# Masked graph attention on one core: VectorE makes the next mask ahead of both lower parts instead of between them

## The chip, the core and the metric

The kernel runs on one core of a Trainium2 chip. A time is the device time of one execution in microseconds (us). The engines are TensorE (PE in the profile, PEld for its weight loads), VectorE (DVE), ScalarE (ACT), GpSimd (POOL) and SyncE (SP, which only issues transfers). Each works through its own list of instructions in order and waits on semaphores for the others.

## What is computed

For 4096 rows x and 4096 neighbours, with an adjacency matrix of 4096 x 4096 integers (about one entry in a thousand is set):

```python
h = jnp.maximum(_layernorm(x, axis=-1), 0.0)
neib_att = jnp.tanh(neigh @ Wn1 + bn1) @ Wn2 + bn2
value = neigh @ Wv + bv
x_att = jnp.tanh(h @ Wx1 + bx1) @ Wx2 + bx2
ws = x_att @ neib_att.T
ws = jax.nn.leaky_relu(ws, negative_slope=0.01)
ws = jnp.where(adj > 0, ws, NEG_BIG)
agg_neib = softmax(ws, axis=1) @ value
out = x + jnp.concatenate([h @ Wfx + bfx, agg_neib], axis=1)
```

## The kernel before, in words

A first phase (the function `neigh_step`, some 50 us) turns the neighbours into `neib` and the transposed rows for `value`. Then comes the main phase, in which every engine runs the same function `step(s, it)` for s = 0, 1, 2, ... The 4096 x 4096 scores are cut into 32 tiles of 128 rows, and each tile into 4 chunks of 1024 columns: 128 chunks, one for each step. Four tiles make a group of 512 rows, 16 steps long. Steps 39 to 70 and 71 to 102 are the two rounds of a loop on the chip, the others are written out; the order is the same in both.

In step s the engines do this, each in its own order:

- **PE** (line 920): `turn(s, 0)` transposes four 128 x 128 blocks of finished weights of the group before into the buffer `ps_turned[0]`; `score(s, ...)` makes the scores of chunk s in one of two halves of `ps_scores` (line 872 adds the mask through an identity matrix, for the left half of the chunk alone from step 19 on; line 873 adds the product of `neib` and `xs`); `product(s, -2)` does three matmuls (lines 915 to 917) on the block pair turned in the step before; `turn(s, 1)` fills `ps_turned[1]`; `product(s, -1)`. Behind these come small jobs for the next group of rows (lines 819, 826, 834, 842) or for the last one (line 932).
- **ACT** (line 503): `hi(s, 0)` copies `ps_turned[0]` to `pt_hi` (line 501), then the Relu pass over chunk s (line 524), `hi(s, 1)`, and in every odd step the exponential of two chunks (line 536).
- **POOL** (line 427): from step 19 on a pass over the right half of chunk s that adds the mask (line 433); it waits for the Relu pass of the same chunk. In every odd step the load of the next two chunks of adjacency (line 412) follows it, from a ring of four. Small sums for the output (lines 369, 376) and a Newton iteration (lines 387 to 404) come behind.
- **DVE** (line 670): the custom pass over chunk s - 1 (line 688), which adds the leaky part and takes the row maximum, and waits for POOL's pass over that chunk; `lo(s, 0)` (line 667), the lower part `ps_turned[0] - pt_hi`, which waits for ACT's `hi(s, 0)` and for the product that last read the buffer; `mask_of(s + 1)` (line 654), which turns 128 x 1024 adjacency entries into 0 or a large negative number; `lo(s, 1)`. Behind them come, in certain steps, the work for the next group: `x_stats` (line 558), `x_stack_high` and `x_stack_low` (612, 617), `x_left_out` (623), `x_normalise` (606), the last sums (742).

What ties the steps together: PE's `turn(s + 1, 0)` waits for `lo(s, 0)`, since that empties `ps_turned[0]`; `score(s + 1)` waits for `mask_of(s + 1)` and for the custom pass of chunk s - 1; DVE's custom pass waits for POOL. The mask ring has two buffers. Below, the step of a mask, a lower part or a custom pass is that of DVE's list.

In the first 19 steps (s below `POOL_MASKS`) the mask is made at the head of the step, and this is so before and after.

Of the kernel before, what the change touches and what calls it, by code (L numbers as in the profile page):

```python
# [88 lines left out]
def build(nc, x, adj, neigh, wx1, bx1, wx2, bx2, wn1, bn1, wn2, bn2, wv, bv, wfx, bfx, out):  # L89
    assert LOOP_START + LOOPS * PERIOD <= STEPS - ADJ_RING  # L90
    with ExitStack() as ctx:
# [148 lines left out]
        def x_due(s, stage):  # L240

            e = (s - stage) // GSTEPS + 1
            return e if (s - stage) % GSTEPS == 0 and 1 <= e < GROUPS else 0

        def x_bank(e):

            return pa[:, (e + 1) % 2, :] if e else ps[:, 1, 0:BANK]

        def value_due(s):

            v = (s - V_START) // V_STRIDE
            return v if (s - V_START) % V_STRIDE == 0 and 0 <= v < NEIGH_GROUPS else None
# [6 lines left out]
        def chunk_of(s):  # L259

            return s // GSTEPS % 2, s // CHUNKS % TILES, s % CHUNKS
# [289 lines left out]
        def _(dve):  # L551
            def x_stats(e, i, rows_of_x=x_rows):
                if rows_of_x is x_rows:
                    dve.wait_ge(x_rows_in, 16 * (e + 1))
                else:
                    dve.wait_ge(x_ahead_in, 16)
                wait(dve, aggr_done, e)
                dve.bn_stats(stats[:, i, :], rows_of_x[:, i, :]).then_inc(stats_done, 1)
# [10 lines left out]
            def att_high(par, q):  # L569
                dve.wait_ge(second_done, q + 1)  # L570
                dve.tensor_scalar(neib[:, bass.ds(q * GROUP, GROUP)], ps_att[par], b2[:, 0:1], None,
                                  ALU.add).then_inc(att_hi, 1)

            def att_low(par, q):
                dve.wait_ge(att_hi, q + 1)
                for p in (D_HID, 3 * D_HID):
                    part = neib[p:p + D_HID, bass.ds(q * GROUP, GROUP)]
                    last = dve.scalar_tensor_tensor(part, ps_att[par][p:p + D_HID, :], b2[p:p + D_HID, 0:1],
                                                    part.bitcast(FP32), ALU.add, ALU.subtract)
                last.then_inc(att_out, 1)  # L580
# [44 lines left out]
            def value_low(v):  # L625
                dve.wait_ge(v_hi_done, v + 1)
                dve.tensor_tensor(v_halves(v, v_lo), ps_value[:, v % 2], v_halves(v, v_hi).bitcast(FP32),
                                  ALU.subtract).then_inc(v_lo_done, 1)
# [17 lines left out]
            def mask_of(n, it):  # L646

                k = n + PERIOD * it
                dve.wait_ge(adj_ready[n % ADJ_RING // LOAD], 16 * (n // ADJ_RING + 1) + 16 * PERIOD // ADJ_RING * it)
                if n >= 2:  # L650
                    dve.wait_ge(scored, k - 1)
                if n - 2 >= POOL_MASKS:
                    dve.wait_ge(masked, k - 1 - POOL_MASKS)
                dve.tensor_scalar(mask[:, n % 2, :], adj_in[:, n % ADJ_RING, :], 0.0, MASKED, ALU.is_le,  # L654
                                  ALU.mult).then_inc(mask_done, 1)

            def lo(s, u, it):
                b = s - BACK_LAG
                if not 0 <= b < STEPS:
                    return  # L660
                j = 2 * b + u + 2 * PERIOD * it
                dve.wait_ge(hi_done, j + 1)
                if b == 0:
                    dve.wait_ge(second_done, NEIGH_GROUPS)
                if 2 * b + u >= 2:
                    dve.wait_ge(block_used, j - 1)
                dve.tensor_tensor(pt_lo[:, u], pt[:, u], pt_hi[:, (2 * b + u) % HI_RING].bitcast(FP32),  # L667
                                  ALU.subtract).then_inc(lo_done, 1)

            def step(s, it):  # L670
                if s < POOL_MASKS:
                    mask_of(s + 1, it)
                n = s - 1
                if 0 <= n < STEPS:

                    parity, tile, c = chunk_of(n)
                    k = n + PERIOD * it
                    cols = scores[:, parity * TILES + tile, c * CHUNK:(c + 1) * CHUNK]
                    dve.wait_ge(risen, k + 1)
                    if n >= POOL_MASKS:  # L680
                        dve.wait_ge(masked, k + 1 - POOL_MASKS)
                    if c:
                        dve.wait_ge(leaked, k)
                    start = top[:, tile % 2, c - 1:c] if c else -3.0e38
                    if c == 0 and n >= 2 * CHUNKS:
                        dve.wait_ge(top_done, n // CHUNKS - 1 + 2 * TILES * it)
                    dve.sem_inc(joined, 1)
                    dve.tensor_tensor_reduce(cols, ps[:, n % 2], cols, SLOPE, start, ALU.add, ALU.max,  # L688
                                             top[:, tile % 2, c:c + 1]).then_inc(leaked, 1)
                lo(s, 0, it)  # L690
                if POOL_MASKS <= s < STEPS - 1:
                    mask_of(s + 1, it)
                if value_due(s - 2) is not None:
                    value_low(value_due(s - 2))
                if s == 1:
                    att_high(1, NEIGH_GROUPS - 1)
                    att_low(1, NEIGH_GROUPS - 1)
                lo(s, 1, it)
                if 0 <= n < STEPS and n % CHUNKS == CHUNKS - 1:
                    dve.wait_ge(leaked, n + 1 + PERIOD * it)  # L700
                    if n >= 2 * CHUNKS:

                        dve.wait_ge(exp_done, (n // CHUNKS - 1) * HALVES + 2 * TILES * HALVES * it)
                    dve.tensor_scalar(neg_top[:, n // CHUNKS % 2, :], top[:, n // CHUNKS % 2, CHUNKS - 1:CHUNKS],
                                      -1.0, None, ALU.mult).then_inc(top_done, 1)
                for i in range(TILES):
                    if e := x_due(s, X_STATS + i):
                        x_stats(e + 2 * it, i)
                    if e := x_due(s, X_NORM[i]):
                        x_normalise(e + 2 * it, i)  # L710
                if e := x_due(s, X_AGGR):
                    x_aggr(e + 2 * it)
                if e := x_due(s, X_STACK):
                    x_stack_high(e + 2 * it, e % 2, x_bank(e))
                if e := x_due(s, X_STACK + 1):
                    x_stack_low(e + 2 * it, e % 2, x_bank(e))
                if s == 1:
                    x_left_out(0, pa[:, 0, :])
                if e := x_due(s, X_LEFT):
                    x_left_out(e + 2 * it, x_bank(e))  # L720
                b = s - SUM_LAG
                if b >= 0 and b % GSTEPS == 0 and b // GSTEPS < GROUPS:
                    g = b // GSTEPS + 2 * it
                    parity = b // GSTEPS % 2
                    dve.wait_ge(exp_done, (g + 1) * TILES * HALVES)
                    if b:
                        dve.wait_ge(sums_done, g)
                    dve.reduce_sum(row_sum[:, :], sums[:, parity], axis=AX.X).then_inc(row_sum_done, 1)
                    dve.wait_ge(row_sum_done, g + 1)
                    if b:  # L730
                        dve.wait_ge(right_done, g)
                    dve.reciprocal(inv_sum[:, parity, :], row_sum[:, :]).then_inc(sums_done, 1)
                b = s - FIN_LAG
                if b >= 0 and b % GSTEPS < 2 and b // GSTEPS < GROUPS:
                    g = b // GSTEPS + 2 * it
                    parity = b // GSTEPS % 2
                    if b % GSTEPS == 0:
                        dve.wait_ge(agg_turned, g + 1)
                        dve.wait_ge(sums_done, g + 1)
                        dve.wait_ge(right_summed, 2 * (g + 1))  # L740
                    for i in range(b % GSTEPS * TILES // 2, (b % GSTEPS + 1) * TILES // 2):
                        last = dve.scalar_tensor_tensor(
                            x_right[:, i, :], pa[:, parity, i * P:(i + 1) * P], inv_sum[:, parity, i:i + 1],
                            x_right[:, i, :], ALU.mult, ALU.add)
                    if b % GSTEPS == 1:
                        last.then_inc(right_done, 1)

            encode(dve, neigh_step)
            main(dve, step)

        @block.tensor
# [224 lines left out]
```

## Time and profile before

| | us |
|---|---|
| median of 3 runs | 558.13 |
| the runs | 557.27 to 559.64 |
| the profiled execution | 560.0 |
| its span in the trace | 558.3 |

| engine | busy, us | share of the span |
|---|---|---|
| PE | 506.4 | 91% |
| DVE | 479.9 | 86% |
| ACT | 433.3 | 78% |
| POOL | 211.7 | 38% |

The profile comes from one execution; 1.7 us of its 560.0 lie outside the span of the trace. A busy time counts the time in which an instruction of the engine runs, waiting excluded. Matmuls overlap each other, so a step's length on PE is better read from where its first transposition starts to where the next step's starts.

### The profile page before, as it was taken

The page shows a single profiled execution, that of the slowest core. Times are in us where ns is not written, and L with a number is a line of the kernel's source. Part 1 is how long each engine was busy: PE and PEld are TensorE (multiplying, and loading weights), DVE is VectorE, ACT ScalarE, POOL GpSimd, SP SyncE. Part 2 cuts the span into 40 slices and gives each one's busy share as a digit, 9 for nine tenths or more (in the row PEclk, how much of TensorE's full clock was granted, in tenths as well). Part 3 has the DMA queues.
Part 4 walks back from the last instruction along what each step waited for, and adds up shares of the span by engine and source line. Part 5 has one row for each costly group of instructions (what it writes and reads, how often), then busy time and mean ns, then how long its engine had stood idle before and what let it go on. Part 6 is the DMA issues. An engine that isn't in the chain of part 4 may idle for free. (4 is left out here: it accounts for less than half of the span.)

```text
span 558.3 us, 9763 instructions
## 1 busy us (share of the span) xinstructions
PE 506.4 (91%) x2759; PEld 378.2 (68%) x2759; DVE 479.9 (86%) x883; ACT 433.3 (78%) x585; POOL 211.7 (38%) x325
## 2 busy tenths in 40 slices
PE   5797889699999999999997999999999999998996
PEld 4454656476777667676875677766777687776784
DVE  2669887999999999999997999989998999996654
ACT  2564488798888888888887888888888889897653
POOL 1401113245534654455432663455445534350100
PEclk8899799999999999999999999999999999999999
DMA  7852774554356544664356444654465445530100
GB/s 200 190 173 38 129 144 80 110 108 82 60 86 125 112 75 76 131 134 77 58 106 142 75 69 80 128 100 76 75 129 99 71 62 98 113 56 1 38 2 19
DMA packets 38012, 51.96 MB, mean 93 GB/s; under 512 B 3920, under 2 KB 29776, under 8 KB 37968
## 3 DMA queue, kind: packets, MB, share of 16 engines
q0 software_dynamic: 9216, 33.56, 37.0%
q1 hardware_dynamic: 28752, 17.90, 11.0%
q8 instruction: 17, 0.28, 0.2%
q14 instruction: 27, 0.22, 0.1%
HBM read 80.81 MB, written 4.19 MB: 152 GB/s over the span
## 5 line engine op out<-in xcount | busy, mean ns | idle before, releaser
L433 POOL TENSOR_TENSOR scores<-scores,mask 128x512 f32<-128x512 f32 x109 | 129.8, 1191 | 207.2 <-ACT scores L524 207.2
L667 DVE TENSOR_TENSOR pt_lo<-ps_turned,pt_hi 128x512 fp32r<-128x512 f32 x256 | 175.1, 685 | 30.6 <-PE ps_product L917 14.5
L501 ACT ACTIVATE pt_hi<-ps_turned 128x512 fp32r<-128x512 f32 x256 | 152.6, 597 | 58.4 <-PE ps_turned L896 53.2
L896 PE MATMUL ps_turned<-ident,scores 128*128 128x128 f32 x1024 | 158.2, 277 | 14.3 <-DVE pt_lo L667 13.9
L896 PEld LDWEIGHTS ps_turned<-ident,scores 128*128 128x128 f32 x1024 | 119.2, 140 | 64.8 <-DVE pt_lo L667 35.7
L524 ACT ACTIVATE scores<-ps_scores 128x1024 f32<-128x1024 f32 x128 | 131.2, 1025 | 32.0 <-PE ps_scores L873 29.5
L688 DVE CUSTOM_DVE_ANT_0 scores<-ps_scores,scores,top 128x1024 f32<-128x1024 f32 x96 | 122.3, 1274 | 8.6 <-POOL scores L433 4.4
L536 ACT ACTIVATE scores<-scores,neg_top 128x2048 f32<-128x2048 f32 x64 | 127.8, 1997 | 0.0
L915 PE MATMUL ps_product<-pt_hi,v_hi 128*128 128x512 f32 x256 | 113.1, 442 | 0.1
L873 PE MATMUL ps_scores<-neib,xs 128*128 128x512 f32 x256 | 109.8, 506 | 0.0
L917 PE MATMUL ps_product<-pt_lo,v_hi 128*128 128x512 f32 x256 | 101.3, 396 | 0.0
L916 PE MATMUL ps_product<-pt_hi,v_lo 128*128 128x512 f32 x256 | 100.7, 393 | 0.0
L654 DVE TENSOR_SCALAR mask<-adj_in 128x1024 bf16<-128x1024 bf16 x128 | 89.4, 699 | 4.5 <-DMA adj_in<-in_adj 3.5
L872 PE MATMUL ps_scores<-mask,ident_bf 128*128 128x512 bf16 x147 | 57.3, 390 | 18.7 <-DVE mask L654 12.2
L917 PEld LDWEIGHTS ps_product<-pt_lo,v_hi 128*128 128x128 f32 x256 | 48.1, 188 | 11.1
L873 PEld LDWEIGHTS ps_scores<-neib,xs 128*128 128x128 f32 x256 | 49.8, 195 | 3.7
L915 PEld LDWEIGHTS ps_product<-pt_hi,v_hi 128*128 128x128 f32 x256 | 48.4, 189 | 5.3 <-DVE pt_lo L667 0.7
L916 PEld LDWEIGHTS ps_product<-pt_hi,v_lo 128*128 128x128 f32 x256 | 48.6, 190 | 4.6
L412 POOL DMA_DIRECT2D adj_in<-in_adj x64 | 36.9, 577 | 35.7 <-DVE mask L654 35.6
L688 DVE CUSTOM_DVE_ANT_0 scores<-ps_scores,scores 128x1024 f32<-128x1024 f32 x32 | 39.1, 1222 | 6.6 <-ACT scores L524 2.2
L872 PEld LDWEIGHTS ps_scores<-mask,ident_bf 128*128 128x128 bf16 x147 | 14.4, 98 | 33.9 <-DVE mask L654 18.9
L376 POOL TENSOR_TENSOR x_right<-x_right,b_v 128x256 f32<-128x256 f32 x16 | 11.8, 741 | 23.4 <-DMA x_right<-in_x 23.2
(76 smaller groups left out, 393.7 us busy)
## 6 DMA issues: line engine op xcount, KB each, us to landing
adj_in<-in_adj POOLq DMA_DIRECT2D x64, 512.0 KB, 5.5
scores<-in_L_gnn_neigh SPq DMA_DIRECT2D x8, 512.0 KB, 4.2
x_rows<-in_x SPq DMA_DIRECT2D x8, 512.0 KB, 6.9
x_left<-in_x SPq DMA_DIRECT2D x8, 256.0 KB, 5.7
x_right<-in_x SPq DMA_DIRECT2D x8, 256.0 KB, 2.8
out_h<-x_left SPq DMA_DIRECT2D x8, 256.0 KB, 2.3
out_h<-x_right SPq DMA_DIRECT2D x8, 256.0 KB, 4.9
scores<-in_x SPq DMA_DIRECT2D x1, 512.0 KB, 4.7
```

The source lines that it names most:

```text
L433: pool.tensor_tensor(half, half, mask[:, s % 2, BANK:CHUNK], ALU.add).then_inc(masked, 1)
L501: act.activation(pt_hi[:, (2 * b + u) % HI_RING], pt[:, u], ACT.Copy).then_inc(hi_done, 1)
L524: act.activation(scores[:, parity * TILES + tile, c * CHUNK:(c + 1) * CHUNK], ps[:, s % 2], ACT.Relu, scale=RISE).then_inc(risen, 1)
L536: act.activation(cols, cols, ACT.Exp, bias=neg_top[:, tile % 2, :], accum_out=sums[:, parity, tile, c // 2:c // 2 + 1]).then_inc(exp_done, 1)
L654: dve.tensor_scalar(mask[:, n % 2, :], adj_in[:, n % ADJ_RING, :], 0.0, MASKED, ALU.is_le, ALU.mult).then_inc(mask_done, 1)
L667: dve.tensor_tensor(pt_lo[:, u], pt[:, u], pt_hi[:, (2 * b + u) % HI_RING].bitcast(FP32), ALU.subtract).then_inc(lo_done, 1)
L688: dve.tensor_tensor_reduce(cols, ps[:, n % 2], cols, SLOPE, start, ALU.add, ALU.max, top[:, tile % 2, c:c + 1]).then_inc(leaked, 1)
L873: last = pe.matmul(ps[:, s % 2, half], xs[:, parity, tile * P:(tile + 1) * P], neib[:, c * CHUNK + h * BANK:c * CHUNK + (h + 1) * BANK], s ...
L896: last = pe.transpose(pt[:, u, i * P:(i + 1) * P], scores[:, parity * TILES + i, n * P:(n + 1) * P], ident[:, :])
L915: pe.matmul(acc, v_hi[:, n, :], pt_hi[:, b2_ % HI_RING, :], start=n == 0, stop=False)
L916: pe.matmul(acc, v_lo[:, n, :], pt_hi[:, b2_ % HI_RING, :], start=False, stop=False)
L917: pe.matmul(acc, v_hi[:, n, :], pt_lo[:, b2_ % 2, :], start=False, stop=n == BLOCKS - 1).then_inc(block_used, 1)
```

## The change

The call of `mask_of(s + 1, it)` stands ahead of `lo(s, 0, it)` instead of behind it:

```diff
-                lo(s, 0, it)
                 if POOL_MASKS <= s < STEPS - 1:
                     mask_of(s + 1, it)
+                lo(s, 0, it)
                 if value_due(s - 2) is not None:
                     value_low(value_due(s - 2))
```

The lists of PE, ACT, POOL and SP are the same as before. On DVE, here in the written-out steps around a step that ends with `x_left_out` (L623), it stood before (L688 is the custom pass with its read-out, L667 a lower part, L654 the mask):

```order
L688 ISA scores,top<-ps_scores,scores,top 128x1024 [waits leaked,risen,masked]
L688 ISA top 128x1
L667 TENSOR_TENSOR pt_lo<-ps_turned,pt_hi 128x512 [waits block_used,hi_done]
L654 TENSOR_SCALAR mask<-adj_in 128x1024 [waits masked,scored,adj_ready1]
L667 TENSOR_TENSOR pt_lo<-ps_turned,pt_hi 128x512 [waits block_used,hi_done]
L623 TENSOR_TENSOR x_left<-ps_product,x_left 128x512 [waits x_wide,x_summed]
L688 ISA scores,top<-ps_scores,scores,top 128x1024 [waits leaked,risen,masked]
```

and now, in the step that ends with `x_left_out` and the one behind it:

```order
L654 TENSOR_SCALAR mask<-adj_in 128x1024 [waits masked,scored,adj_ready1]
L667 TENSOR_TENSOR pt_lo<-ps_turned,pt_hi 128x512 [waits block_used,hi_done] x2
L623 TENSOR_TENSOR x_left<-ps_product,x_left 128x512 [waits x_wide,x_summed]
L688 ISA scores,top<-ps_scores,scores,top 128x1024 [waits leaked,risen,masked]
L688 ISA top 128x1
L654 TENSOR_SCALAR mask<-adj_in 128x1024 [waits masked,scored,adj_ready0]
L667 TENSOR_TENSOR pt_lo<-ps_turned,pt_hi 128x512 [waits block_used,hi_done] x2
```

The mask has moved ahead of the first lower part, behind the custom pass, and the two lower parts now follow each other. No instruction is added or removed, and each keeps the semaphores that it waits for: the mask waits for the adjacency load (`adj_ready`), for the scores two steps back (`scored`) and for POOL's pass that last read its buffer (`masked`).

## Rows read from the trace of the kernel before

**Rows 1.** The page: span, and busy time of each engine.

```profile
span 558.3 us, 9763 instructions
PE 506.4 (91%) x2759; PEld 378.2 (68%) x2759; DVE 479.9 (86%) x883; ACT 433.3 (78%) x585; POOL 211.7 (38%) x325
```

**Rows 2.** Groups by line, 107.72 to 502.4 us: busy, mean ns of one | idle before.

```profile
L667 DVE TENSOR_TENSOR pt_lo<-ps_turned,pt_hi 128x512 fp32r<-128x512 f32 x214 | 146.4, 684 | 12.1 <-ACT pt_hi L501 9.6
...
L654 DVE TENSOR_SCALAR mask<-adj_in 128x1024 bf16<-128x1024 bf16 x107 | 79.0, 738 | 1.1 <-DMA adj_in<-in_adj 1.1
```

**Rows 3.** Timeline, 301 to 308 us: start, us, engine, line, operation.

```profile
301.01 0.42 DVE L654 TENSOR_SCALAR mask<-adj_in 128x1024 bf16<-128x1024 bf16 x1
301.94 1.28 DVE L688 CUSTOM_DVE_ANT_0 scores<-ps_scores,scores,top 128x1024 f32<-128x1024 f32 x1
...
303.28 0.69 DVE L667 TENSOR_TENSOR pt_lo<-ps_turned,pt_hi 128x512 fp32r<-128x512 f32 x1
...
303.63 1.15 POOL L433 TENSOR_TENSOR scores<-scores,mask 128x512 f32<-128x512 f32 x1 [4.83 <-ACT scores L524]
...
303.88 1.18 DVE L654 TENSOR_SCALAR mask<-adj_in 128x1024 bf16<-128x1024 bf16 x1
...
304.79 0.66 PE L896 MATMUL ps_turned<-ident,scores 128*128 128x128 f32 x4
...
307.26 1.16 POOL L433 TENSOR_TENSOR scores<-scores,mask 128x512 f32<-128x512 f32 x1 [2.48 <-ACT scores L524]
```

**Rows 4.** Timeline, PE, 453.8 to 457.3 us: one step without a wait.

```profile
453.85 0.60 PE L896 MATMUL ps_turned<-ident,scores 128*128 128x128 f32 x4
...
456.80 0.60 PE L842 MATMUL ps_product<-w_fx,x_rows_t 128*128 128x128 f32 x4
457.24 0.60 PE L896 MATMUL ps_turned<-ident,scores 128*128 128x128 f32 x4
```

**Rows 5.** Busy time by stretch: stretch, its length, busy us (instructions) of PE, PEld, DVE, ACT, POOL, clock.

```profile
199.00:232.74 33.74, 31.57 (x178) 24.59 (x177) 32.95 (x64) 28.45 (x38) 16.39 (x28) 1.00 0.45 80
232.74:258.44 25.70, 25.17 (x138) 18.26 (x137) 23.76 (x45) 22.39 (x33) 12.81 (x14) 1.00 0.64 123
479.57:502.40 22.83, 22.18 (x123) 17.19 (x122) 20.70 (x39) 21.55 (x31) 10.60 (x11) 1.00 0.43 73
```

**Rows 6.** The mask alone (line 654), first and last of these stretches: DVE busy, clock.

```profile
199.00:232.74 33.74, 7.02 (x9) 1.00 0.45 80
...
479.57:502.40 22.83, 3.68 (x7) 1.00 0.43 73
```

**Rows 7.** Waits of PEld, 199.00 to 232.74 us: total, times, longest.

```profile
PEld ps_turned L896 <- DVE pt_lo L667: 2.9, 5, 0.8
PEld ps_scores L872 <- DVE mask L654: 1.8, 4, 0.9
```

**Rows 8.** Timeline, DVE and POOL, 199 to 224 us: custom passes and POOL's next passes.

```profile
199.00 1.23 DVE L688 CUSTOM_DVE_ANT_0 scores<-ps_scores,scores 128x1024 f32<-128x1024 f32 x1
...
200.28 1.17 POOL L433 TENSOR_TENSOR scores<-scores,mask 128x512 f32<-128x512 f32 x1 [1.56 <-ACT scores L524]
...
222.22 1.27 DVE L688 CUSTOM_DVE_ANT_0 scores<-ps_scores,scores,top 128x1024 f32<-128x1024 f32 x1
223.23 1.16 POOL L433 TENSOR_TENSOR scores<-scores,mask 128x512 f32<-128x512 f32 x1 [2.42 <-ACT scores L524]
```

**Rows 9.** Timeline, 311.3 to 311.4 us: a mask and a POOL pass that start together.

```profile
311.35 0.41 DVE L654 TENSOR_SCALAR mask<-adj_in 128x1024 bf16<-128x1024 bf16 x1
311.36 1.42 POOL L433 TENSOR_TENSOR scores<-scores,mask 128x512 f32<-128x512 f32 x1 [1.66 <-ACT scores L524]
```

**Rows 10.** Line 412, the adjacency loads: from issue to landing.

```profile
DMA to landing us min/median/max: 5.2/5.5/8.2
```

**Rows 11.** Timeline, 485 to 491.5 us: an adjacency load and the first mask from it.

```profile
485.15 0.57 POOL L412 DMA_DIRECT2D adj_in<-in_adj  x1
...
491.30 0.64 DVE L654 TENSOR_SCALAR mask<-adj_in 128x1024 bf16<-128x1024 bf16 x1
```

## Prediction

> **What bounds the kernel now.** I read the page first: in a span of 558.3 us PE is busy 91%, DVE 86% [rows 1]. Neither share names the bound, so I took the groups by line over the steps in which the change acts, custom pass 19 at 107.72 us to the last but one at 502.4. A mask takes 738 ns on average there, more than a lower part with its 684 [rows 2]. The timeline says why. A mask that runs alone takes 0.42 us (301.01). One that starts while POOL's pass of line 433 is under way ends 0.28 behind that pass: POOL 303.63 + 1.15 = 304.78, mask 303.88 + 1.18 = 305.06 [rows 3]. I call this a collision. Against 0.42 each, 107 masks carry (738 - 420) x 107 = 34 us of it, all DVE time. It delays `lo(s, 1)`, the next custom pass, and PE's scores, which wait for the mask.
>
> Where does PE pay for it? A step of PE without a wait lasts 457.24 - 453.85 = 3.39 us with a small job of four matmuls, and 0.44 less without it (457.24 - 456.80), so 2.95 [rows 4]. The 16 steps of a group of rows fall into two kinds:
>
> - Nine in which DVE has much extra work (stacks, `x_left_out`, `x_normalise`, last sums). In 199.00 to 232.74 us DVE is busy 32.95 of 33.74 [rows 5]. Seven of PE's nine steps carry a small job, so PE alone would need 7 x 3.39 + 2 x 2.95 = 29.6; it waits 2.9 for a lower part and 1.8 for a mask [rows 7]. DVE sets the pace here. Six such stretches lie in the span.
> - Seven in which PE has the extra work (lines 819, 826, 834). In 232.74 to 258.44 PE is busy 25.17 of 25.70 [rows 5], and DVE's waiting costs almost nothing.
>
> The last dozen steps, without extra work, are a third kind: PE 22.18, DVE 20.70, ACT 21.55 busy of 22.83 [rows 5], nearly even.
>
> **The change, part by part.** Nothing is added or taken away; the mask takes the place of the first lower part (303.28 instead of 303.88 in [rows 3]), 0.6 us earlier, and that lower part starts 0.42 later. The instruction behind a custom pass can start about 1.2 us after the pass began, just as it ends (1.28 and 1.27 long in [rows 3, 8], with a little overlap).
>
> *Collisions in the nine steps.* Their masks take 7.02 us [rows 6], 7.02 - 9 x 0.42 = 3.24 more than alone. What stays of that depends on where POOL's next pass begins. On today's timeline it lies between 0.6 and 2 behind the custom pass: 1.28 in the first of the nine (199.00 to 200.28), 1.01 in the seventh (222.22 to 223.23) [rows 8]. In three of nine it is under 1.2, so that a mask moved there would still collide. That of the seventh would start at about 223.45 and end 0.28 behind 223.23 + 1.16 = 224.39, so after 1.22 us, 0.8 too long. Three of these are 2.4 at the most; the other two have less of the pass left, and I take 1.8. Saved: 3.24 - 1.8 = 1.4 per stretch, bounds 0.8 and 3.24. PE has room for all of it (33.74 - 29.6 = 4.1). Six stretches: **8.4 us**, bounds 5 and 19.
>
> *The lower part 0.42 later* is what PE's `turn(s + 1, 0)` waits for. In the seven steps it costs nothing: the lower part ends at 303.28 + 0.69 = 303.97 and the transposition starts at 304.79 [rows 3], 0.82 of cover. In the nine steps it replaces a wait for the mask, since the scores come 0.5 behind that transposition. If the cover went, 0.42 a step would be paid.
>
> *The last steps.* Masks there take 3.68 for seven, 0.74 above 0.42 each [rows 6], so at most 0.7 to gain. Against it, a mask that starts just ahead of POOL's pass holds that pass up: 1.42 us for one that starts with a mask, 1.16 alone [rows 9, 3], so 0.26. In these steps DVE waits for POOL, and a pass held up in each of six pairs of steps costs 6 x 0.26 = 1.6. I take 1.0 lost. The Trainium skill (SBUF, section "Who interferes with whom") speaks against the change here: VectorE and GpSimd share a port pair, and whichever instruction comes first keeps it whole, so that the other blocks fully. By that the pass would be held 0.41, the whole mask, and the loss would be 2.5; the row shows 0.26, and I go by the row.
>
> *The adjacency load.* The mask also waits for its load, and both lower parts now stand behind that wait. One load is issued at 485.15 and its mask starts at 491.30 [rows 11], 6.15 later; 0.6 earlier is 5.55, and the median landing is 5.5, the longest 8.2 [rows 10]. So about every second load will just be waited for, by tenths, most of it under the 0.82 of cover. I take 0.4 lost; the bounds are 0 and, if a wait of 0.3 reached PE at every second of the 107 masks, 16.
>
> Sum: 8.4 - 1.0 - 0.4 = 7.0 us. Against the profiled execution, 560.0 - 7.0 = 553.0. That execution is 1.9 above the median of the runs, so I forecast **551.0 us**, 1.3% less than 558.1. About 0.5% (2.8 us) is what a measurement of this kernel can tell from no change.
>
> **The rivals.**
>
> *All masks come clear.* POOL's pass starts 2.47 behind the transposition of its step (304.79 to 307.26 [rows 3]), and that follows the lower part, which now ends about 1.2 + 0.42 + 0.69 = 2.3 behind the custom pass. So the pass begins at least 4.8 behind one custom pass, and the next mask starts 1.2 behind the next custom pass: they meet only where DVE's step is longer than 3.6 us. Without collisions the nine steps average (33.74 - 3.24) / 9 = 3.39. That speaks for it; against it, some of the nine are longer than the average. It gives 6 x 3.24 - 1.4 = 18 us: 540.
>
> *The waiting only changes its place.* Collisions that stay as many as now, or loads that land later than 6 us, take up what is saved; the masks' excess stays near 34 us, or a wait for the load appears ahead of line 654. For it: the margin of 0.05 to the load, the three of nine. Against: DVE has waited for a load once in these 107 masks, for 1.1 us [rows 2]. It gives 557, give or take 2.
>
> *Collisions on the path to PE: slower.* A collision now delays both lower parts, and so the transposition, which it did not touch before. In the seven steps it is 0.8 + 0.42 against a cover of 0.82, so 0.4 for PE; with three a stretch and six stretches 7.2 us. In the last steps there is no cover: six times 0.8, 4.8 us. In the nine, every second mask colliding is 4.5 x 0.8 = 3.6 instead of 3.24, six times 0.4, 2.2 us. Together 14.2; if half of it occurs, 7 us, so 567 against the profiled execution and 565 as a median. It decides where POOL's pass begins within 1.2 us behind the custom pass. For it: a collision lengthens DVE's step to over 3.6, the condition for the next. Against: it also delays the transposition, and with it POOL's next pass, by as much.
>
> That the change does not do what it says is ruled out by the order shown above.
>
> **How the numbers follow.** All masks clear 0.18, the forecast 0.40, no change 0.20, slower 0.22. The range takes in the forecast, no change, the better part of the first and half of the last, and leaves out about 0.2: 541 to 564. Under 555.3 lie the first and nearly all of the second, 0.55; above 560.9 the last, 0.22; between them 0.23.
>
> **What would show it.** Right: the mean of line 654 falls from 738 to about 550 ns or less, the nine steps shorten to about 32.3 us with PE's waits for lower part and mask together under 4.0 there, the seven stay near 25.7, and line 433's mean rises a little above its 1.16. The forecast is wrong in the first term if the mean falls and the nine steps keep their length, in the cover if the wait of line 896 for line 667 grows in the seven, and in the last term if line 654 waits more than about 5 us for its loads.

## The result, and the profile after

The change makes the kernel slower: a median of 560.32 us over 35 runs (555.48 to 567.84) against 554.89 for the kernel before over 35 runs beside them, ratio 1.0078, 95% interval 1.0056 to 1.010. The ratio leaves out six runs of the changed kernel that lay over 1.5% above its fastest; the medians of all runs differ by 1.0%. Forecast were 551.0 us and a gain. The three runs ahead of the prediction, with a median of 558.13, lay in the upper part of the 552.36 to 559.64 that the kernel before spans.

The page of the profiled execution after (560.0 us, like that of before):

```profile
span 558.3 us, 9763 instructions
PE 497.4 (89%) x2759; PEld 379.0 (68%) x2759; DVE 463.3 (83%) x883; ACT 438.9 (79%) x585; POOL 210.4 (38%) x325
```

The spans are equal, and say nothing: all that lies ahead of custom pass 18 (counted from 0), which the change does not touch, happened to be 6.6 us shorter here. The change acts from that pass on. From there to custom pass 126 it takes 405.6 us (96.89 to 502.46), and 398.9 before (103.50 to 502.36). So 6.7 us were lost, although DVE is busy 16.6 us less over the span [rows 1].

The groups by line in this stretch, 96.9 to 502.46 us (busy, mean ns of one | idle before, and what ended it):

```profile
L667 DVE TENSOR_TENSOR pt_lo<-ps_turned,pt_hi 128x512 fp32r<-128x512 f32 x216 | 145.1, 685 | 34.3 <-ACT pt_hi L501 20.6 <-PE ps_product L917 12.1
L896 PE MATMUL ps_turned<-ident,scores 128*128 128x128 f32 x865 | 134.7, 278 | 33.6 <-DVE pt_lo L667 33.2
...
L654 DVE TENSOR_SCALAR mask<-adj_in 128x1024 bf16<-128x1024 bf16 x108 | 59.7, 553 | 4.6 <-DMA adj_in<-in_adj 4.6
```

The mean of a mask fell from 738 to 553 ns [rows 2], as forecast. But the idle time of DVE ahead of a lower part rose from 12.1 us to 34.3, and PE stands 33.2 us ahead of a transposition, waiting for a lower part. Over the whole span this wait is 34.9 us; on the page of before it was 13.9:

```profile
L896 PE MATMUL ps_turned<-ident,scores 128*128 128x128 f32 x1024 | 158.2, 277 | 14.3 <-DVE pt_lo L667 13.9
```

In return PE's wait for a mask (line 872) fell from 12.2 us to 2.5 over the span.

The stretches that answer to [rows 5], the nine steps, the seven and the last (length, then busy of PE, PEld, DVE, ACT, POOL):

```profile
195.56:229.00 33.44, 30.25 (x176) 24.45 (x175) 31.63 (x63) 29.17 (x39) 16.27 (x28) 1.00 0.45 82
229.00:255.25 26.25, 25.40 (x140) 18.83 (x139) 22.69 (x45) 22.64 (x31) 12.63 (x14) 1.00 0.60 119
478.02:502.46 24.44, 22.77 (x126) 17.75 (x125) 21.15 (x39) 21.67 (x30) 10.59 (x11) 1.00 0.41 72
```

The mask alone in the first and the last of them, to be read beside [rows 6]:

```profile
195.56:229.00 33.44, 5.42 (x9) 1.00 0.45 82
...
478.02:502.46 24.44, 3.84 (x7) 1.00 0.41 72
```

And the wait of PEld (PE's weight loads) in the nine steps, for [rows 7]:

```profile
PEld ps_turned L896 <- DVE pt_lo L667: 5.0, 5, 1.8
```

In the nine steps DVE got what was forecast: masks of 5.42 us instead of 7.02, DVE busy 31.63 instead of 32.95. The stretch became only 0.30 us shorter, 33.44 against 33.74. PEld no longer waits for a mask (1.8 before), but 5.0 for a lower part instead of 2.9; of PE itself, these waits were 0.9 and 1.2 before, and are 0 and 3.2 now. The seven steps became 0.55 longer, the last ones 1.61.

One collision, in the timeline, shows how. The columns are start, duration, engine, line, operation; the lines of other engines are left out:

```profile
349.30 1.22 DVE L688 CUSTOM_DVE_ANT_0 scores<-ps_scores,scores 128x1024 f32<-128x1024 f32 x1
349.49 0.60 PE L896 MATMUL ps_turned<-ident,scores 128*128 128x128 f32 x4
350.10 1.16 POOL L433 TENSOR_TENSOR scores<-scores,mask 128x512 f32<-128x512 f32 x1 [1.26 <-ACT scores L524]
350.44 0.09 DVE L688 DVE_READ_ACCUMULATOR2_ANT top<- 128x1 f32 x1
350.44 1.11 DVE L654 TENSOR_SCALAR mask<-adj_in 128x1024 bf16<-128x1024 bf16 x1
...
351.46 1.27 DVE L667 TENSOR_TENSOR pt_lo<-ps_turned,pt_hi 128x512 fp32r<-128x512 f32 x2
...
352.20 0.66 PE L896 MATMUL ps_turned<-ident,scores 128*128 128x128 f32 x4 [1.41 <-DVE pt_lo L667]
```

POOL's pass began at 350.10, the mask at 350.44; it ended 0.29 behind the pass. Only then came the lower part, and PE's transposition, which could have started at about 350.8 (352.20 less 1.41), stood 1.41 us. PE's step, from the start of its first transposition at 347.67 to 352.20, lasted 4.5 us, where 3.4 is usual there. In the kernel before the mask of the same chunk collided too and took 0.57 us, but behind the first lower part: PE waited 0.31 for that.

```profile
350.86 1.23 DVE L688 CUSTOM_DVE_ANT_0 scores<-ps_scores,scores 128x1024 f32<-128x1024 f32 x1
...
351.74 1.16 POOL L433 TENSOR_TENSOR scores<-scores,mask 128x512 f32<-128x512 f32 x1 [1.16 <-ACT scores L524]
...
352.01 0.69 DVE L667 TENSOR_TENSOR pt_lo<-ps_turned,pt_hi 128x512 fp32r<-128x512 f32 x1
352.62 0.57 DVE L654 TENSOR_SCALAR mask<-adj_in 128x1024 bf16<-128x1024 bf16 x1
352.75 0.65 PE L896 MATMUL ps_turned<-ident,scores 128*128 128x128 f32 x4 [0.31 <-DVE pt_lo L667]
```

The lower part ended 1.84 us behind the start of its custom pass there, and 2.85 behind it in the new order, where a clean mask (one of 0.42 us) ahead of it makes it about 2.2. So 0.4 of the 1.0 us comes from the mask's place, and 0.6 from the collision.

The two timelines can be summed over steps 20 to 127, a step being the time from PE's first transposition to that of the next step. Before, 65 masks took over 0.5 us; a wait of PE for the lower part followed in 20 of these steps, never over 0.41, 6.6 us in all. After, it is 18 masks, and PE waited in every one of these steps, 0.85 to 1.41, 20.4 us in all. These 18 steps became 12.2 us longer. Two steps whose mask came late only because it waited for its load (1.50 and 2.11) became 3.6 longer. The other 88 became 9.3 shorter. So DVE time was gained, and the few collisions left took more than that away. This is one execution of each kernel; a delay can carry over from one step to the next, so the shares are rough.

### The profile page after: what moved, and what is told of

The parts are those of the page before. It is cut to its first block and busy times, and to the rows that moved or that the text cites. A ratio compares the mean times of both kernels' runs of the same rounds, so it can differ in the third digit from the quotient of the medians.

```text
span 558.3 us, 9763 instructions
## 1 busy us (share of the span) xinstructions
PE 497.4 (89%) x2759; PEld 379.0 (68%) x2759; DVE 463.3 (83%) x883; ACT 438.9 (79%) x585; POOL 210.4 (38%) x325
## 5 line engine op out<-in xcount | busy, mean ns | idle before, releaser
L667 DVE TENSOR_TENSOR pt_lo<-ps_turned,pt_hi 128x512 fp32r<-128x512 f32 x256 | 172.5, 686 | 52.7 <-PE ps_product L917 26.5
L896 PE MATMUL ps_turned<-ident,scores 128*128 128x128 f32 x1024 | 158.9, 278 | 35.4 <-DVE pt_lo L667 34.9
L688 DVE CUSTOM_DVE_ANT_0 scores<-ps_scores,scores,top 128x1024 f32<-128x1024 f32 x96 | 122.5, 1276 | 7.0 <-issue 4.8
L654 DVE TENSOR_SCALAR mask<-adj_in 128x1024 bf16<-128x1024 bf16 x128 | 68.8, 538 | 8.4 <-DMA adj_in<-in_adj 8.3
L688 DVE CUSTOM_DVE_ANT_0 scores<-ps_scores,scores 128x1024 f32<-128x1024 f32 x32 | 39.1, 1220 | 2.8 <-ACT scores L524 1.0
L842 PEld LDWEIGHTS ps_product<-w_fx,x_rows_t 128*128 128x128 f32 x128 | 19.3, 195 | 2.5
```

The costliest lines, as they stand in the source:

```text
L896: last = pe.transpose(pt[:, u, i * P:(i + 1) * P], scores[:, parity * TILES + i, n * P:(n + 1) * P], ident[:, :])
```

## The experiments

Two theories stood against each other. **Loads:** the mask, now 0.6 us earlier, waits for its adjacency load (in this stretch 4.6 us after, 1.1 before), with both lower parts behind it. **PE's path:** the lower part comes late, either by the mask's 0.42 us alone or by the collisions that are left. Ratios are to the kernel before, on the same chip, with 95% intervals.

**Loads taken away, in both orders.** POOL issues the load ahead of its pass:

```diff
             def step(s, it):
+                n = s - LOAD + 1 + ADJ_RING
+                if n % LOAD == 0 and ADJ_RING <= n < STEPS:
+                    pool.wait_ge(mask_done, s + 1 + PERIOD * it)
+                    load_adj(n, n // CHUNKS + 2 * TILES * it)
                 if POOL_MASKS <= s < STEPS:
...
-                n = s - LOAD + 1 + ADJ_RING
-                if n % LOAD == 0 and ADJ_RING <= n < STEPS:
-                    pool.wait_ge(mask_done, s + 1 + PERIOD * it)
-                    load_adj(n, n // CHUNKS + 2 * TILES * it)
```

Expected of the new order with it:

> The changed kernel, but POOL issues each adjacency load ahead of its pass over the chunk instead of behind it, some 1.2 to 2.5 us earlier. Load theory (the mask now stands in front of both lower parts and waits for its load, 8.3 us in the profile after against 3.5 before): the waits of line 654 for the load fall under 2 us and most of the loss goes, ratio to the kernel before 0.998 to 1.002. Path theory (the lower part comes 0.42 us later, or a collision later, and PE's transposition waits for it): the waits for the load go as well, but PE's wait of line 896 for line 667 stays at 50 us or more and the ratio at 1.005 to 1.009.

Measured: 563.56 us, ratio 1.0124 (1.0067 to 1.0182). No mask waits for a load any more between custom pass 18 and 126, and PE's wait of line 896 for line 667 stays, 33.2 us in the whole span.

> The kernel before with the same early load, the control of the run with the new order. Both theories: the one wait of 1.1 us in the steps looked at goes, ratio 0.996 to 1.001. The difference of the two runs is the new order without waits for loads: 0 by the load theory, 3 to 5 us by the path theory.

Measured: 558.33 us, ratio 1.0051 (1.0015 to 1.0087), slower than both theories said; why an early load costs the old order half a per cent was not followed further. The two runs differ by 0.7% (0.3 to 1.2%, worked out from the spread of their runs), as the two orders do without this edit. The load theory of the difference falls.

**The new order in a part of the steps.**

```diff
+                first = (s - 13) % GSTEPS < 9 and s < 118
-                if POOL_MASKS <= s < STEPS - 1:
+                if first and POOL_MASKS <= s < STEPS - 1:
                     mask_of(s + 1, it)
                 lo(s, 0, it)
+                if not first and POOL_MASKS <= s < STEPS - 1:
+                    mask_of(s + 1, it)
```

and once more with the condition turned round.

> The new order only in the nine steps of each group in which DVE has extra work (45 to 53, 61 to 69 and so on, the first from 29 to 37), the old order elsewhere. Path theory: the nine steps save some tenths of a us as in the profile after (33.4 against 33.7 us), the other steps are as before: ratio 0.996 to 1.001. Load theory: about half of the waits for loads stay, ratio 1.002 to 1.005.

Measured: 555.36 us, ratio 0.9985 (0.995 to 1.0019).

> The new order in all steps but those nine. Path theory: the loss is made here, by the steps in which PE has the extra work (0.5 us per group) and by the last dozen (2.3 us), ratio 1.006 to 1.011. Load theory: the other half of the waits, ratio 1.002 to 1.005. My forecast's first term (collisions in the nine saved by the new order) would have this run slower than the changed kernel by 8 us, so 1.02.

Measured: 563.44 us, ratio 1.0116 (1.0075 to 1.0158). As far as these two runs tell, the loss is made outside the nine steps, and in the nine there is no gain that can be measured: neither the 8.4 us that I had forecast nor more than 2.8, the lower end of the interval.

**Collisions taken away.** POOL's pass over chunk s waits until the mask of chunk s + 1 is made:

```diff
                     pool.wait_ge(risen, s + 1 + PERIOD * it)
+                    pool.wait_ge(mask_done, min(s + 2, STEPS) + PERIOD * it)
```

> The changed kernel with one wait more: POOL's pass over chunk s starts only when the mask of chunk s + 1 is made, so that the two never meet. Collision theory (in the new order few masks collide, but each one holds up both lower parts, and PE's next transposition waits 0.85 to 1.4 us for the first): no mask over 0.5 us, the PE steps of 4.57 us go (three in each group of 16, three in the last dozen), some 20 of them by about 1 us: 20 us less than the changed kernel, ratio to the kernel before 0.965 to 0.980. Rival (the lower part's 0.42 us is what costs, with or without a collision): PE's waits for line 667 stay, ratio 1.000 to 1.010. A second rival (POOL's pass, held up, comes too late for the custom pass): DVE waits for line 433 grow from 0 to over 10 us, ratio over 1.000.

Measured: 564.74 us, ratio 1.0216 (1.0167 to 1.0265), against the theory. Its waits of DVE say why (in all, times, longest):

```profile
DVE mask L655 <- DMA adj_in<-in_adj: 25.0, 35, 2.5
DVE pt_lo L668 <- PE ps_product L918: 21.9, 45, 1.4
DVE pt_lo L668 <- ACT pt_hi L502: 20.5, 39, 1.6
...
DVE scores L689 <- POOL scores L434: 5.5, 17, 0.4
```

No mask took over 0.46 us between custom pass 18 and 126, but 35 masks (in the whole span) waited for loads: the load stands behind the held pass in POOL's list, and came later with it. The waits for POOL's pass are small, so the second rival is not it. The run had taken one cost away and put another in its place.

> The kernel before with the same wait on POOL. Collision theory: its 65 slow masks go, which hold up one lower part and the scores by 0.3 to 0.6 us each, but POOL's pass is held up by as much as 1 us and the custom pass behind it: ratio 0.980 to 1.000, and slower than the new order with the wait. Rival (0.42 us later is what costs): faster than the new order with the wait.

Measured: 570.49 us, ratio 1.0302 (1.0268 to 1.0337): slower than the new order with the wait, as expected, but far above the 0.980 to 1.000 that the theory gave. In the old order the pass is held longer, and the custom pass waits 22.5 us for it.

**Collisions and loads taken away together,** the held pass with the early load ahead of it:

> The new order with POOL's pass held until the next mask is made, as in the run before, and with the load issued ahead of that pass. That run had no collision and yet was 2% slower; its masks waited 21.6 us for loads, which stand behind the held pass. Collision theory: with the loads early those waits fall under 3 us and what the collisions cost comes back: ratio to the kernel before 0.980 to 0.992, near the run with the mask at the head, although no mask and no lower part is made earlier than in the changed kernel. Rival (not the collisions but the lower part 0.42 us later): 1.003 to 1.015. Rival (the held pass itself comes too late for the custom pass): waits of line 688 for line 433 over 10 us and a ratio over 1.0.

Measured: 547.07 us, ratio 0.9856 (0.9812 to 0.99). The mask, the lower parts and the custom pass stand in DVE's list as in the changed kernel. Beside the run with the early load alone (1.0124) the only edit is the wait of POOL, and it takes 2.6% off by the ratios, some 15 us. The groups by line over its whole span, and the nine and seven steps:

```profile
L668 DVE TENSOR_TENSOR pt_lo<-ps_turned,pt_hi 128x512 fp32r<-128x512 f32 x256 | 172.4, 688 | 48.0 <-ACT pt_hi L502 26.1 <-PE ps_product L918 20.9
L438 POOL TENSOR_TENSOR scores<-scores,mask 128x512 f32<-128x512 f32 x109 | 126.4, 1160 | 194.7 <-ACT scores L525 128.3 <-DVE mask L655 66.0
L655 DVE TENSOR_SCALAR mask<-adj_in 128x1024 bf16<-128x1024 bf16 x128 | 55.0, 430 | 4.2 <-DMA adj_in<-in_adj 4.1
```

```profile
312.35:343.93 31.58, 29.99 (x172) 24.25 (x174) 29.84 (x63) 28.17 (x36) 15.61 (x28) 1.00 0.55 93
343.93:369.57 25.64, 25.50 (x138) 18.90 (x139) 21.92 (x45) 22.60 (x33) 12.89 (x15) 1.00 0.56 111
```

A mask now averages 430 ns. POOL is held 66.0 us in all by the masks, and it costs little, since POOL is idle most of the time: the custom pass waits 6.0 us for POOL's pass in the whole span, 0.6 in the changed kernel. The nine steps take 31.58 us, 2.2 less than before; the seven take 25.64, about what they took before [rows 5].

The fourth corner, the old order with both edits:

> The old order with POOL's pass held until the next mask is made and with the early load: the fourth corner beside the two early-load runs without the held pass (old order 1.005, new order 1.012) and the new order with it (0.986). It tells what the mask's place is worth once nothing collides. With the mask behind the first lower part POOL's pass is held 0.6 us longer and the custom pass waits for it, as in the run of the old order with the held pass alone (22.5 us of waits for line 433, 35.2 put down to issue): 1.010 to 1.030, slower than the new order by 3%. If instead the 0.42 us by which the new order delays the lower part were what costs, it would come out under 0.986.

Measured: 563.51 us, ratio 1.0155 (1.0123 to 1.0187); waits for POOL's pass are 22.5 us again. So the sign of the change depends on whether the mask and POOL's pass meet. With collisions the new order is 0.7% slower than the old; with POOL held it is 3% faster than the old order held likewise, and 2% faster than the old order with the early load alone. The 3% are not the mask's place alone, since the hold itself costs the old order those waits; how the two orders compare with neither collisions nor such waits is not shown.

**The mask ahead of the custom pass,** right behind POOL's last pass, with the early load:

```diff
-                if s < POOL_MASKS:
+                if s < STEPS - 1:
                     mask_of(s + 1, it)
...
-                if POOL_MASKS <= s < STEPS - 1:
-                    mask_of(s + 1, it)
                 lo(s, 0, it)
```

> The mask ahead of the custom pass in every step, right behind POOL's last pass, where it cannot meet the next; the load ahead of POOL's pass, as the mask needs it earlier. Collision theory: no slow mask but where POOL's small jobs run, ratio 0.965 to 0.985, although the lower part starts as late as in the changed kernel. Rival (0.42 us later): 1.000 to 1.015. The loads may be late here: waits of line 654 over 5 us would raise either number.

Measured: 546.28 us, ratio 0.9854 (0.982 to 0.9889), just above the 0.965 to 0.985 expected. The lower part starts no earlier in a step than in the changed kernel, and yet this is, with the held pass and early load (0.9856), the fastest kernel of the study: a second way of keeping the mask and the pass apart, with the same gain.

> The mask at the head of the step, but the load behind POOL's pass as before. If the mask's place alone gives the gain of the run with the mask at the head, 0.980 to 0.992. If a mask made earlier needs its load earlier, as the run with the held pass suggests, every second mask waits 1 to 2 us, over 50 us in all, both lower parts and the custom pass behind it: 1.01 to 1.06. I expect the second.

Measured: 582.57 us, ratio 1.0449 (1.0387 to 1.0511): the masks wait 40.9 us for loads in 43 waits, fewer than the 50 that I expected. A mask made earlier is worth something only with a load that is issued earlier.

> Mask, first lower part, custom pass, second lower part, with the early load: no collision, and the lower part 1.2 us earlier than in the run with the mask at the head. If the lower part's 0.42 us costs PE at all, this is faster than 0.985, by up to 2%. If PE's path is covered once the collisions are gone, it is equal within 0.5%, or slower where the lower part waits for ACT's copy (26 us in the run with the mask at the head) and now holds up the custom pass.

Measured: 564.38 us, ratio 1.0189 (1.0141 to 1.0237). Its waits, whole span:

```profile
DVE pt_lo L667 <- PE ps_product L915: 60.0, 109, 2.0
...
PE ps_turned L894 <- DVE pt_lo L667: 7.6, 7, 5.0
```

PE hardly waits for a lower part, but the lower part waits 60 us for the product that last read its buffer, with the custom pass behind it. So a lower part ahead of the custom pass brings nothing here; it is 3% slower than the mask alone at the head. As it brought this new wait, the run does not tell what the lower part's 0.42 us is worth. That comes from the run with the held pass and early load, which keeps the 0.42 us and is 1.4% faster than the kernel before.

## Why the prediction was wrong

- **What bounds the kernel: right.** Masks that meet POOL's pass are long, and DVE sets the pace in the nine steps; without collisions these take 31.6 us.
- **How much collision time stays: right.** The mean of a mask was to be about 550 ns and is 553; in the nine steps 1.64 us over the bare nine masks were left (5.42 - 3.78), and 1.8 were forecast, though from two collisions (1.34 and 1.11 us) and not from three.
- **"Saved: 1.4 per stretch": the step that failed.** It took DVE time saved for time saved. The stretch became 0.30 shorter, not 1.4, and the run with the new order in the nine steps alone shows no measurable gain. A collision that is left lies between the custom pass and the lower part that PE waits for; PE waited 1.41 us behind one of them, against 0.31 in the old place, and 20.4 us behind all 18, against 6.6 behind the 65 of before. The forecast charged the remaining collisions with 0.6 each on average, as DVE time, and left what they do to PE to the last rival. The waits of 2.9 and 1.8 that it took for PE's are those of PEld; PE itself stood 1.2 and 0.9 there.
- **The cover of 0.82 in the seven steps: wrong.** It was read from a step without a collision behind the custom pass. With one (a mask of 1.22 us in the stretch shown) PE waited 0.85, and the seven took 0.55 more. The rival had 0.4 for this.
- **The last steps: too small.** Lost were 1.6 us in the stretch shown, for which 1.0 were taken. The reason was another. The custom pass waited 0.4 us for POOL's pass in both kernels, so a pass held up cost nothing more. But one mask of 1.32 us now stood ahead of a lower part, and PE waited 1.41 behind it. A pass that started with a mask took 1.42 us again, so the 0.26 of that term was the right size.
- **The loads: larger in the profile, not the cause.** Waits of 4.6 us instead of 1.1, where 0.4 were taken. Behind the two longest PE waited 1.89 and 2.65 us, so the 6.7 us of this one execution are not collisions alone. But in the runs without such waits the new order is 0.7% behind the old one all the same.
- **The rivals.** The last one, collisions on PE's path, is the mechanism that won, with 0.22. Its time, 565, was too high: it had half of the worst case, and the measured loss is 4.3 us by the ratio. "All masks come clear" gave 540; with the collisions taken away by hand the kernel comes to 547. The time itself, 560.32 us, lies inside the stated 541 to 564; that is no merit, as this range held a gain, no change and half of a loss.

What each single collision adds to the 6.7 us lost is read from one pair of traces and not tested one by one. That collisions are what the new order pays for is shown by the run that differs from another in POOL's wait alone.

## What to carry to other kernels

An operation that another engine can stretch should not stand ahead of the one that the bounding engine waits for, even where it is stretched less often there: count what a collision delays, not only how long it lasts. If an engine with time to spare is the partner of the collision, let that one wait: one wait of POOL for a semaphore turned a loss of 1.2% into a gain of 1.4%. And look at what stands behind the wait in its list: here the load had to be moved ahead of it first.

## What the runs showed of the hardware

When a mask and POOL's pass overlap, the second to start is held, whichever it is. A mask that met POOL's pass ended right behind it: 0.29 us in the timeline above, 0.28 in the kernel before. Alone it takes 0.42, so the one above was held 1.11 - 0.42 = 0.69 us of the 0.82 that the pass still ran. A POOL pass that met a mask was held likewise. The one at 343.19 us, 0.03 behind the start of a mask of 0.42, took 1.42 us, 0.26 above its 1.16 alone, while the mask still ran 0.39:

```profile
343.16 0.42 DVE L654 TENSOR_SCALAR mask<-adj_in 128x1024 bf16<-128x1024 bf16 x1
343.19 1.42 POOL L433 TENSOR_TENSOR scores<-scores,mask 128x512 f32<-128x512 f32 x1 [1.71 <-ACT scores L524]
```

Both were held 0.13 us less than the rest of the first. It is 0.13 to 0.14 for all 83 masks over 0.5 us that started inside a pass in the two profiles, and 0.13 to 0.15 for the 25 passes that started with at least 0.2 us of a mask still to run.

The Trainium skill (SBUF — State Buffer, section "Who interferes with whom") says that an instruction that comes second is blocked for the whole of the first. The trace agrees in both directions but for these 0.13 us; the 0.26 that the prediction set against 0.41 is this difference, and no exception to the block.

POOL's waits count for little only while nothing waits for POOL: it stood 66.0 us for masks in the run of 547.07 us, where the custom pass waited 6.0 for it, but in the old order the same hold made the custom pass wait 22.5.
